# The transfers of the transposed row maxima are issued by ScalarE instead of SyncE

## The edit

The function that waits for the copy and issues the two transfers is now called on ScalarE, directly behind ScalarE's copy, for both halves of every group. SyncE's three calls of it are gone, and nothing in SyncE's order takes their place: its Q and K loads now wait for the exponentials of the group before alone. Sizes, addresses and the semaphores that the transfers raise are as they were.

```diff
--- before.py
+++ after.py
@@ -1028,13 +1028,13 @@
     def sp_load_v(self, sp, b):
         sp.dma_start(self.mem.Vraw[:], self.v_v[:, bass.ds(b * KT, KT), :]).then_inc(self.b.v_loaded, 16)
 
-    def sp_load_maxima(self, sp, g, j):
+    def act_load_maxima(self, act, g, j):
 
         m, s = self.mem, self.b
-        sp.wait_ge(s.m_out, 2 * g + j + 1)
+        act.wait_ge(s.m_out, 2 * g + j + 1)
         for part in range(2):
             row = m.Q[g % BUFFERS][MAX_ROWS + part:MAX_ROWS + part + 1, j].bitcast(F32)
-            sp.dma_start(row.rearrange("p h (t n) -> p (h t) n", n=P),
+            act.dma_start(row.rearrange("p h (t n) -> p (h t) n", n=P),
                          m.mT[j][part * HALF:(part + 1) * HALF, :].bitcast(F32)).then_inc(s.m_loaded[j], 16)
 
     M_LOADS = 16 * 2
@@ -1049,7 +1049,6 @@
     def sp_step_b(self, sp, g):
         s = self.b
         b, hg = divmod(g, GROUPS)
-        self.sp_load_maxima(sp, g, 1)
         if 0 < g < ALL_GROUPS - 2:
             sp.wait_ge(s.exps, (g * s.R) * HG)
             self.sp_load_qk(sp, g + 2)
@@ -1058,8 +1057,6 @@
         if hg == 2 and b + 1 < B:
             sp.wait_ge(s.v_spread, g + 2)
             self.sp_load_v(sp, b + 1)
-        if g + 1 < ALL_GROUPS:
-            self.sp_load_maxima(sp, g + 1, 0)
 
     def pool_rows(self, pool, own, n):
 
@@ -1171,6 +1168,7 @@
             if g > 0:
                 act.wait_ge(s.m_loaded[j], self.M_LOADS * g)
             act.activation(m.mT[j][:], s.psM[0:2 * HALF, self.columns(g, item, P)], ACT.Copy).then_inc(s.m_out, 1)
+            self.act_load_maxima(act, g, j)
 
     def act_take_sums(self, act, g, j):
         m, s = self.mem, self.b
@@ -1499,7 +1497,6 @@
             self.sp_load_qk(sp, 1)
             self.sp_store_qk(sp, UNITS - 1, 0)
             self.sp_store_v(sp, UNITS - 1)
-            self.sp_load_maxima(sp, 0, 0)
             self.sp_store_qk(sp, UNITS - 1, 1)
             sp.wait_ge(a.v_stored, 16 * UNITS)
             self.sp_load_v(sp, 0)
```

## The computation

```python
x = x + 0.5 * ffn(layernorm(x))     # 8 experts, top 2, gates from a softmax
# attention, on h = layernorm(x)
Q, K, V = (split_heads(h @ W.T + b) for W, b in ((Wq, bq), (Wk, bk), (Wv, bv)))
Q, K = rope(Q, pos), rope(K, pos)
scores = einsum('bhqd,bhkd->bhqk', Q, K) / sqrt(16)
scores = where(causal, scores, NEG_INF)
weights = softmax(scores, axis=-1)
attn = einsum('bhqk,bhkd->bhqd', weights, V)
x = x + concat_heads(attn) @ Wo.T + bo
x = x + 0.5 * ffn(layernorm(x))
```

## Where the time went without the edit

| | |
|---|---|
| median time | 611.48 us (610.66 to 614.05) |
| span of the profiled execution, slowest core | 609.2 us |
| spans of the 8 cores | 594.4 to 609.2 us |
| busy: TensorE / VectorE / ScalarE / GpSimd | 89% / 73% / 43% / 29% |
| granted TensorE clock, median of die 0 / die 1 | 0.957 / 0.926 |
| chain that ended last | PE 61%, DMA 17%, DVE 7% |
| of that, the transfers of the maxima | 14% |

### Profiler output for the unedited kernel

How to read it: one execution, slowest core, us unless ns; L and a number is a source line. 1 busy time by engine, 2 the same in 40 slices (tenths; PEclk the granted TensorE clock), 3 DMA queues, 4 the chain that set the end, 5 groups by cost and what they waited for, 6 DMA issues and landing times.

```text
span 609.2 us, 8481 instructions; the slowest of 8 cores (594.4 to 609.2 us)
## 1 busy us (share of the span) xinstructions
PE 543.8 (89%) x2880; PEld 375.7 (62%) x2880; DVE 443.6 (73%) x1245; ACT 261.2 (43%) x593; POOL 175.9 (29%) x222
## 2 busy tenths in 40 slices
PE   1799899999787699979969799898999889999997
PEld 0578688888564356545535455554554668878885
DVE  4588897986879668757747677576782578888765
ACT  4330353323242367646646466475677631212100
POOL 3013444271874522112111121202122412301101
PEclk9989899999886889989979899899999999999999
DMA  7711006059588900804708043160220030200010
GB/s 213 157 36 55 15 18 190 19 155 178 168 173 215 166 3 0 140 20 84 137 8 141 20 103 56 33 120 11 62 103 19 6 119 5 69 2 34 2 43 27
DMA packets 26940, 47.60 MB, mean 78 GB/s; under 512 B 3144, under 2 KB 19376, under 8 KB 25360
## 3 DMA queue, kind: packets, MB, share of 16 engines
q1 hardware_dynamic: 26896, 47.05, 33.0%
HBM read 29.77 MB, written 16.91 MB: 77 GB/s over the span
## 4 chain that ended last, share of the span: by engine, by line
PE 61%; DMA 17%; DVE 7%; SPq 5%; issue 4%; POOL 3%; ACT 3%; POOLq 0%; DVEq 0%; ACTq 0%
PE ps_upper L476 18%; DMA Qop<-mT 14%; PE ps_lower L476 13%; PE ps_upper L1264 10%; PE ps_upper L1280 7%; PE ps_lower L1247 7%; DVE ps_lower L1144 2%; ACT W L1208 2%; SPq L1037 2%; DMA Vraw<-v 2%; SPq L335 1%; PE ps_lower L464 1%; PE ps_lower L1356 1%; PE ps_upper L464 1%; DMA v<-V 1%
## 5 line engine op out<-in xcount | busy, mean ns | idle before, releaser
L1144 DVE CUSTOM_DVE_ANT_0 ps_lower<-ps_lower,mask 128x256 f32<-128x256 f32 (+7 forms) x256 | 188.4, 783 | 78.7 <-PE ps_lower L1247 76.5
L1208 ACT ACTIVATE W<-ps_upper 128x512 f32<-128x512 f32 (+3 forms) x384 | 164.0, 497 | 99.5 <-PE ps_upper L1264 97.4
L1264 PE MATMUL ps_upper<-Qop,Kop 128*128 128x512 f32 (+2 forms) x384 | 127.3, 395 | 22.5 <-DMA Qop<-mT 21.9
L1247 PE MATMUL ps_lower<-Kop,Qop 126*128 126x512 f32 (+2 forms) x384 | 120.2, 391 | 8.1 <-DVE mx L1144 7.0
L1264 PEld LDWEIGHTS ps_upper<-Qop,Kop 128*128 128x128 f32 x384 | 70.0, 198 | 83.9 <-ACT W L1208 47.7
L1125 POOL TENSOR_SCALAR_AFFINE_SELECT W<-W 128x512 f32<-128x512 f32 x64 | 40.6, 635 | 215.2 <-ACT W L1208 215.2
L476 PE MATMUL ps_lower<-We,xTa 128*128 128x512 f32 x384 | 96.6, 408 | 0.0
L1247 PEld LDWEIGHTS ps_lower<-Kop,Qop 126*128 126x128 f32 x384 | 72.5, 206 | 36.9 <-DVE mx L1144 23.6
L476 PE MATMUL ps_upper<-We,xTc 128*128 128x512 f32 x384 | 92.8, 398 | 0.0
L1280 PE MATMUL ps_upper<-W,V 128*32 128x512 f32 (+3 forms) x768 | 82.8, 513 | 2.3 <-POOL W L1125 2.2
L476 PEld LDWEIGHTS ps_lower<-We,xTa 128*128 128x128 f32 x384 | 73.9, 195 | 17.2
(11 more groups left out here) (138 smaller groups left out, 558.8 us busy)
## 6 DMA issues: line engine op xcount, KB each, us to landing
Qop<-q_split SPq DMA_DIRECT2D x16, 512.0 KB, 7.3
q_split<-part SPq DMA_DIRECT2D x16, 256.0 KB, 3.1
k_split<-part SPq DMA_DIRECT2D x16, 256.0 KB, 3.6
Kop<-k_split SPq DMA_DIRECT2D x8, 512.0 KB, 11.2
Kop<-k_split SPq DMA_DIRECT2D x16, 256.0 KB, 13.1
o_sums<-O SPq DMA_DIRECT2D x32, 68.0 KB
Xa<-in_L_attn_x_dram SPq DMA_DIRECT2D x4, 512.0 KB, 4.3
rawE<-in_L_ffn_We_dram SPq DMA_DIRECT2D x8, 256.0 KB, 6.0
```

The lines of the kernel that those rows point to most:

```text
L1144: dve.tensor_tensor_reduce(tile, tile, m.mask[:, S - w:S], 1.0, LOWEST, ALU.add, ALU.max, m.mx[:, item:item + 1]).then_inc(s.maxed, 1)
L1208: act.activation(m.W[r % SLOTS][:, h, c0:512], s.psS[(r * HG + h) % 3][:, c0:512], ACT.Exp, scale=float(DK) ** -0.5).then_inc(s.exps, 1)
L1247: ins = pe.matmul(s.psM[:, to:to + cols], m.Q[n][0:MAX_ROWS, item // HALF, h, qt % 4 * P:(qt % 4 + 1) * P], m.K[n][0:MAX_ROWS, h, c:c + co ...
L1264: pe.matmul(s.psS[row % 3][:, c:512], K[:, h, kt * P:(kt + 1) * P], Q[:, j, h, c:512], start=True, stop=True).then_inc(s.scores, 1)
```

## Timing with the edit

Slower: a run takes 3.9% more time than it did.

The changed kernel took 636.37 us (634.89 to 638.06) beside 611.66 us for the kernel before: ratio 1.039, 95% interval 1.035 to 1.043. On a second chip it took 630.3 us (630.2 to 631.3) beside 612.2 us, ratio 1.031 (1.027 to 1.034). In some runs of any of these kernels one or both dies of the chip run at a lower granted clock and take longer, and the times of the experiments are those of the other runs. In the profiles of the first chip the cores of one die before the change, and all eight cores after it, were granted at most 0.81 of the clock for most of the time from about 210 to 335 us; in that of the changed kernel on the second chip the stretches without a wait were at 1.00. I take this for the reason why the two ratios differ, and explain only what holds on both chips.

A forecast was written before the change was run, and what follows sets the result against it. TensorE was taken to set attention's pace, busy 199.7 of 220 us. Terms of -21 (waits), -9 (clock), -2 (group 0), +11 (ScalarE's issues) and +7 (new waits) summed to -14 us: 597.5 us, range 584 to 614.

The forecast's parts named there:

- the old waits at the first half would go: Attention, first row of a head group: TensorE's six waits for the maxima transfer vanish, removing about 21 us.
- the price of the moved loads: Attention, second half's transfer: loads moved earlier run when it is issued; a new 1.2 us wait in six groups, +7 us.
- the 11 to 14 us that the prediction named: SyncE's Q and K loads start at the end of the group before, some 11 to 14 us earlier.
- the old wait: First row of a head group: maxima transfer, queued behind Q and K loads, leaves SyncE late, landing at 346.31; six waits, 21.3 us.
- The clock, -9 us: TensorE in attention: granted clock 0.93 in groups with a wait, 1.00 in the last; 1.5 us per group, 9 us gained.
- ScalarE's issues, +11 us: ScalarE behind each copy: 32 issues of 0.575 us, 18.4 us; 0.7 us of each pair on TensorE's path, 11 us.
- the prediction's three gains: Attention: about 21 us of first-row waits removed, 9 us of clock, about 2 us from group 0's late first transfer.
- The rival that the prediction named: Second half's transfer: unsheltered, old 21 us waits move there whole; ScalarE's issues cost 18.4 us; 628 us; chance of slower 0.16.

The follow-up runs named there:

- everything held: Changed kernel with a wait heading every SyncE step: no loads or stores leave before the second-half maxima of its group land; 584.0 to 585.3 us, ratio 0.954.

## Looking back

### Why the prediction was wrong

The change has two effects, and the runs part them. The kernel before took 612.2 us on the chip of the last runs.

1. **The maxima no longer stand behind the stores in SyncE's queue: -28 us.** With the changed issuing, but with SyncE's loads and stores kept back until the second half of the maxima had landed, the kernel took 584.0 us, 0.954 of the kernel before. The first half is still issued 7.6 us behind the loads there, but lands about 9 us before the stores are through, and TensorE no longer waits for it. In the kernel before it landed only when the stores were through. No run keeps the loads and stores back in the same way with SyncE as the issuer, so that ScalarE's queue is what gives the 28 us is argued from these traces, and not shown by itself.
2. **SyncE's loads and stores leave ahead of the second half: +46 us.** This is the main cause of the loss. The changed kernel is the one of point 1 without the hold, and took 630.3 us on the same chip. The loads alone are enough: with only the stores kept back it took 631.6 us. SyncE's old call for the second half had been what kept the Q and K loads (2.0 MB) and the stores of the sums (272 KB) behind it. With the call gone they left at the start of the step, about 7 us ahead of the transfer. It landed 8.4 us behind its issue instead of the median 2.8 us, and TensorE waited 5 to 7 us in each of the five middle groups and about 2 us in the last two. The waits of group 0, up to 5.8 us, are there with and without the hold.

The prediction point by point:

- **That the old waits at the first half would go** was right: in the changed kernel the first half is issued 24 us or more behind the loads and lands in about 2 us, and TensorE waits once in each group for the maxima, at the second half.
- **The failed step: the price of the moved loads.** The prediction saw that they would run when the second half's transfer is issued and that this one has little slack, and put a new wait of 1.2 us in each of six groups, 7 us. It cost 46 us in its place. The wait was 5.6 us in the mean of the five middle groups on core 7 of the first chip. On the slowest core of the second chip the waits sum to 40.5 us in eight, where the slowest core of the kernel before had 24.7 us in seven (on the first chip); with the loads and stores kept back, 4.7 us were left. The loads also did not move by the 11 to 14 us that the prediction named but by about 9 us against the transfer: from 2 us behind its issue to 7 us ahead of it. The sum could have been made from the old trace: there the loads left at 321.5 us and the DMA engines were full for some 13 us behind that. Moved to the start of a step, they leave about 11 us ahead of the moment at which the second half is needed, less than the time in which they keep the engines full.
- **The stores were left out of it.** The prediction put the old wait down to the loads alone. In the old trace it is the stores that held the first half's transfer longest:

```profile
core 1: us, PE busy (x) PEld busy (x) DVE busy (x) ACT busy (x) POOL busy (x), PEclk, DMA share, GB/s
324.00:334.00 10.00, 10.00 (x56) 5.38 (x55) 7.16 (x26) 7.81 (x17) 0.00 (x0) 1.00 1.08 183
334.00:336.00 2.00, 2.00 (x13) 0.74 (x12) 1.83 (x4) 1.58 (x3) 0.00 (x0) 1.00 0.25 37
336.00:346.00 10.00, 7.25 (x43) 4.21 (x41) 7.51 (x14) 4.47 (x13) 2.54 (x4) 0.96 0.07 27
346.00:348.00 2.00, 1.69 (x4) 1.41 (x5) 0.00 (x0) 0.86 (x2) 0.00 (x0) 0.50 0.00 0
```

  The last columns are the DMA share and GB/s. The loads are through at about 335 us, 11 us before the transfer lands at 346.3 us. Until then a share of 0.07, about one engine of 16, moves 27 GB/s: 272 KB at that rate are 10 us. The Trainium skill, page "DMA: Bandwidth & Descriptors", section "Why a DMA increments its semaphore by 16 and not by 1", says that a transfer runs on the largest number of engines up to 16 that divides the slowest dimension of both its sides; a store here has 17 partitions, which makes it one engine by that rule, and the trace agrees with its share of 0.07. With the loads early, holding the stores back gained nothing (631.6 us). With the loads held until the maxima had landed and the stores left early, the kernel took 607.4 us (a single run), beside 584.0 us with both held.
- **The clock, -9 us: not gained.** In the kernel before, TensorE's granted clock in a middle group was 1.00 (2.4 GHz) except behind such a wait, where it was at 0.50 (1.2 GHz) from 346 to 352 us. The prediction took this price off with the old waits; the new ones bring it back. It is gained only where the waits go: with everything held the granted clock was 1.00 over the 220 us of attention looked at.
- **ScalarE's issues, +11 us: too high, for two to a copy.** Waits for exponentials were 50.8 us with everything held and 47.7 us in the kernel before, 3 us more, and the time fell by 28 us of the 32 us that the prediction's three gains (21, 9 and 2 us) sum to; so the issues cost some 3 to 4 us, if those gains were had whole. That is worked out, not measured alone. Two more issues behind each pair, for transfers that TensorE did not need, cost 29 us, so the price is not proportional.
- **The rival that the prediction named,** the old waits moving whole to the second half, is in kind what happened. Its 628 us for the time is near, but by other terms: more waiting than it had (40.5 against 21 us), and 3 to 4 us of ScalarE's issues instead of 18.4 us.

The strongest rival of this account was that ScalarE's issues or its queue are the loss. With SyncE issuing everything and the loads merely moved ahead of the second half, the kernel took 621.8 us with the same 5 to 7 us of wait per middle group; and with ScalarE issuing and SyncE held, it was faster than the kernel before. Both speak against it. (The first ran on another chip, and its time alone is not told apart from the kernel before; its waits are, 30.2 to 36.6 us on the eight cores where they were 9.7 to 24.7 us.) The 9 us between 621.8 and the changed kernel's 630 us I put down to the last two groups, which wait only where the stores precede the maxima. Letting the stores go early in those two groups alone, with everything else held until the landing, took 593.8 us against 584.0 us with all steps held, but on different chips, so that share is argued and not shown.

### What to carry to other kernels

A call that waits in an in-order queue also holds back everything behind it. Before moving it elsewhere, list what it held, compute when that will now leave, and ask which small, urgent transfer it will meet; if it must not, keep the order with an explicit wait for the landing, not for the issue. Here the move with one such wait was worth 4.6%, and without it cost 3.1%. A queue of its own took a small transfer past stores that kept one DMA engine busy, but not past loads that filled all 16: against those it is protected only by what is not in flight.

### What the hardware showed that was not expected

- **A queue of its own gives no shelter from bulk loads, but from stores on one engine.** From the first load until the score that needed them started, second-half maxima took 16.2 us in ScalarE's queue (changed kernel), 16.6 us there with the stores held, and 16.7 us in SyncE's queue behind the loads. The Trainium skill, page "DMA: Bandwidth & Descriptors", section "Issuing engines are not separate DMA queues", says that transfers of all issuing engines run on the same 16 DMA engines and that issuing from several saves only the time of the issue; behind the loads the traces agree. Its section "Queues, rings and completion order" has each engine take turns between queues packet by packet. From that alone I would expect a transfer of 16 KB in all to pass early; behind 2.0 MB of loads it did not, and the measurement decides. Past the stores it did get. Behind them alone it landed in 4.4 us, where about 10 us of stores were in flight, and behind loads and stores it landed 8.4 us after its issue, with some 9 us of stores to go; in the same queue as the stores it took 15.9 us and landed with the last of them. So here the second queue gained more than the time of the issue. Why loads and stores differ was not tried.
- **Leaving at the same moment is not leaving first.** Released by the same copy as the loads, the transfer still landed up to 8.5 us behind its issue and the kernel took 616 to 621 us; with the loads released only after the landing it took 593 to 595 us on that chip.
- **Issues on a compute engine are cheap until the slack behind them is spent.** ScalarE spends 0.51 to 0.61 us on most issues; two behind a copy cost 3 to 4 us over 16 copies, four cost some 29 us more.
